# Mix order, exponential order, first output tiles, and all FFN ring loads on one queue in an eight-core RWKV block with two FFNs

## The edit

Seven edits:

- Mixes: blocks 3 and up make them in the order r, k, v, as block 0 does, and 24 of them over units 11 to 30 (before 11 to 34). Block 1's attention steps up to the mixes come one to two units sooner. Block 2 has its mixes and its k/v steps at other units.
- First output tiles: in the prologue the two first tiles of Wo are loaded after two and six of the eight key/value tiles (before: after all eight), and the sync queue's stores of weight copies start only when the second of them has landed.
- Exponential: at the end of stage w = 0, for blocks 2 and up, ScalarE runs the attention row with the last exponential ahead of evict_c (before: after the first half of it).
- evict_c: ScalarE takes three channels and VectorE five (before four and four); for blocks 0 and 1 both run it after up product 8 of the next stage (before after product 1).
- Splitting of the scales: before, VectorE did it whole in the prologue and ScalarE copied the pieces into srt at up products 10 to 15 of the first stage; now VectorE does it in ten steps at up products 18 to 27 of that stage, directly into srt.
- Ring loads: every wF tile is loaded by the GpSimd queue, in all blocks.
- Transposes: with no ring loads between them on the sync queue, turn_c of rows 2 and 3 are issued one behind the other.

```diff
--- before.py
+++ after.py
@@ -72,8 +72,8 @@
                     r=[0] * 8, t=[0] * 8, o=[0] * 8, nw=0, zb=0, tb=0, sums=0, fr=[0] * 8,
                     add=[0] * 4, x=0)
     if b == 1:
-        return dict(bn=[1, 2, 3, 4], rs=5, z=[6, 6, 7, 7], tr=9,
-                    mix=[9 + n // 2 for n in range(16)] + [17 + 2 * c for c in range(8)],
+        return dict(bn=[0, 1, 2, 3], rs=4, z=[5, 5, 6, 6], tr=7,
+                    mix=[7 + n // 2 for n in range(16)] + [17 + 2 * c for c in range(8)],
                     k=[16 + 2 * c for c in range(8)], v=[17 + 2 * c for c in range(8)],
                     r=[32 + c // 4 for c in range(8)], t=[32 + c // 4 for c in range(8)],
                     o=[34 + i // 2 for i in range(8)], nw=38, zb=38, tb=41, sums=42,
@@ -84,17 +84,19 @@
              fr=[base + 35 + i + 2 * (i // 4) for i in range(8)],
              add=[base + 34 + j for j in range(4)], x=base + 39)
     if b == 2:
-        p.update(bn=[2, 3, 4, 5], rs=9, z=[10] * 4, za=[11] * 4, tr=14,
-                 mix=[14 + n for n in range(16)] + [64 + 2 * c for c in range(8)],
+        ku = [28, 29, 31, 32, 34, 35, 37, 38]
+        p.update(k=ku, v=[u + 1 for u in ku], bn=[2, 3, 4, 5], rs=9, z=[10] * 4, za=[11] * 4, tr=14,
+                 mix=[14 + 3 * n // 4 for n in range(16)] + [70 + c for c in range(8)],
                  r=[84 + 3 * c for c in range(8)], t=[84 + 3 * c for c in range(8)])
     else:
         p.update(bn=[0, 1, 2, 3], rs=5, z=[6, 6, 7, 7], za=[7, 7, 8, 8], tr=11,
-                 mix=[11 + n for n in range(24)],
+                 mix=[11 + 5 * n // 6 for n in range(24)],
                  r=[48] * 3 + [64 + 2 * (c - 3) for c in range(3, 8)],
                  t=[64, 64] + [65 + 2 * (c - 3) if c > 3 else 65 for c in range(2, 8)])
     return p
 
 
+MIX_ORDER = [(0, 1, 2) if b in (1, 2) else (2, 0, 1) for b in range(NB)]
 PLAN = [plan_of(b) for b in range(NB)]
 
 
@@ -117,9 +119,10 @@
 
 
 def mix_count(b, s, c):
-    return 24 * b + 8 * ((s + 1) % 3 if b == 0 else s) + c + 1
-
-
+    return 24 * b + 8 * MIX_ORDER[b].index(s) + c + 1
+
+
+TURN_ACT, TURN_DVE = (0, 1, 2), (4, 5, 6, 3, 7)
 O_ORDER = [(hf, j) for hf in range(2) for j in range(TT)]
 
 
@@ -186,7 +189,6 @@
         c_sc = [sem(f"c_sc{w}") for w in range(2)]
         ldF = [sem(f"ldF{i}") for i in range(NF)]
         ldA = [sem(f"ldA{i}") for i in range(NA)]
-        rlF = [sem(f"rlF{i}") for i in range(NF)]
         rlA = [sem(f"rlA{i}") for i in range(NA)]
         ldH = [sem(f"ldH{i}") for i in range(8)]
         stF = [sem(f"stF{i}") for i in range(NF)]
@@ -197,7 +199,7 @@
         p_trA, p_kv, p_r, p_o = sem("p_trA"), sem("p_kv"), sem("p_r"), sem("p_o")
         p_trB, p_fr, d_trA = sem("p_trB"), sem("p_fr"), sem("d_trA")
         p_up, p_q, p_dn, p_sc = sem("p_up"), sem("p_q"), sem("p_dn"), sem("p_sc")
-        a_ew0, a_ew, a_srt = sem("a_ew0"), sem("a_ew"), sem("a_srt")
+        a_ew0, a_ew = sem("a_ew0"), sem("a_ew")
         a_lnA, a_rsA, a_evA, a_u = sem("a_lnA"), sem("a_rsA"), sem("a_evA"), sem("a_u")
         a_ek0, a_ek, a_ln, a_rc = sem("a_ek0"), sem("a_ek"), sem("a_ln"), sem("a_rc")
         a_tr, a_evB, a_fr, a_up = sem("a_tr"), sem("a_evB"), sem("a_fr"), sem("a_up")
@@ -231,20 +233,13 @@
         def scales_in(w):
             return TC[0:96, 2048 * w:2048 * (w + 1)].bitcast(F32)
 
-        def split_scales(w, i):
-            return (bb if w else ek)[i][0:96, :].bitcast(BF16)
-
-        cast_n, load_n, store_n = [0] * NF, [0] * NF, [0] * NF
+        load_n, store_n = [0] * NF, [0] * NF
         ring = []
         for n in range(FALL):
             i = n % NF
             before = store_n[i]
-            if cast_here(n):
-                cast_n[i] += 1
-                landed = ldF[i], 16 * cast_n[i]
-            else:
-                load_n[i] += 1
-                landed = rlF[i], 16 * load_n[i]
+            load_n[i] += 1
+            landed = ldF[i], 16 * load_n[i]
             if stored_here(n):
                 store_n[i] += 1
             ring.append((wF[i], landed[0], landed[1], 16 * before, 16 * store_n[i]))
@@ -484,13 +479,13 @@
                     if m == 0 and w == 0 and i == 0:
                         pe.wait_ge(v_TB, 8 * b + 8)
                     if m == 0 and w == 1 and b < 2 and i == 0:
-                        pe.wait_ge(a_evC, 8 * b + 8)
-                        pe.wait_ge(v_evC, 8 * b + 8)
+                        pe.wait_ge(a_evC, 6 * b + 6)
+                        pe.wait_ge(v_evC, 10 * b + 10)
                     if m == 0 and w == 1 and b >= 2:
-                        if k < 4:
-                            pe.wait_ge(a_evC, 8 * b + 4 + k + 1)
+                        if k in TURN_ACT:
+                            pe.wait_ge(a_evC, 6 * b + 3 + TURN_ACT.index(k) + 1)
                         else:
-                            pe.wait_ge(v_evC, 8 * b + k + 1)
+                            pe.wait_ge(v_evC, 10 * b + 5 + TURN_DVE.index(k) + 1)
                     o = 1024 * (m % 2) + 128 * k
                     ins = pe.matmul(ps[m % 4][:], tile[:, o:o + 128], src[:, 512 * k:512 * (k + 1)],
                                     start=(i == 0), stop=(i == KT - 1))
@@ -561,7 +556,7 @@
                         down(pos, 1, q, j)
                     if (b, w) == (1, 0) and j == 1:
                         pe.wait_ge(c_sel, 16)
-                        pe.wait_ge(a_srt, 6)
+                        pe.wait_ge(v_sc, 11)
                     if (b, w) == (1, 0) and j > 1:
                         for u in range(4):
                             scale(j - 2, u)
@@ -632,7 +627,7 @@
                 evict_turned(b, "A", G1, B1, 2, p_trA, a_evA)
                 for n in range(16 if b in (1, 2) else 24):
                     yield p["mix"][n]
-                    mix(b, (n // 8 + 2) % 3 if b == 0 else n // 8, n % 8)
+                    mix(b, MIX_ORDER[b][n // 8], n % 8)
                 if b == 0:
                     for c in range(KT):
                         gate_tanh(b, c)
@@ -709,7 +704,7 @@
             def evict_c(b, last):
                 act.wait_ge(d_trC3 if last else d_trC, 16 * (b + 1) if last else 48 * (b + 1))
                 o, n = (384, 128) if last else (0, 384)
-                for c in range(4):
+                for c in TURN_ACT:
                     h = turned_of(b)[:, 512 * c + o:512 * c + o + n]
                     act.activation(out=h, in_=h, func=AF.Identity, scale=vcol(G3, c),
                                    bias=vcol(B3, c)).then_inc(a_evC, 1)
@@ -750,28 +745,21 @@
                     else:
                         act.activation(out=h, in_=ps[m % 4][:], func=AF.Silu,
                                        bias=vcol(FB1, m)).then_inc(a_up, 1)
-                    if pos == 0 and 10 <= m < 16:
-                        v, i = divmod(m - 10, 3)
-                        act.wait_ge(v_sc, 11)
-                        act.activation(out=srt[32 * i:32 * (i + 1), v * D:(v + 1) * D],
-                                       in_=split_scales(v, i)[32 * i:32 * (i + 1), :],
-                                       func=AF.Copy).then_inc(a_srt, 1)
                     if pw == 0 and m % 3 == 2 and m < 12:
                         between(pb, m // 3)
                     if pw == 1 and 4 <= m < 8:
                         final(pb, m - 4)
                     rows.to(pos, m)
-                    if pw == 0 and pb < 2 and m == 1:
+                    if pw == 0 and pb < 2 and m == 8:
                         evict_c(pb, False)
                         evict_c(pb, True)
                 rows.to(pos, 43)
                 if w == 0:
                     for j in range(TT):
                         rstd_c(b, j)
-                        if j == 3 and b >= 2:
-                            evict_c(b, False)
                         rows.to(pos, 44 + j)
                     if b >= 2:
+                        evict_c(b, False)
                         evict_c(b, True)
                 elif b == NB - 1:
                     rows.to(pos, 44)
@@ -1054,7 +1042,7 @@
             def evict_c(b, last):
                 ve.wait_ge(d_trC3 if last else d_trC, 16 * (b + 1) if last else 48 * (b + 1))
                 o, n = (384, 128) if last else (0, 384)
-                for c in range(4, KT):
+                for c in TURN_DVE:
                     h = turned_of(b)[:, 512 * c + o:512 * c + o + n]
                     ve.tensor_scalar(out=h, in0=h, scalar1=vcol(G3, c), scalar2=vcol(B3, c),
                                      op0=OP.mult, op1=OP.add).then_inc(v_evC, 1)
@@ -1079,6 +1067,21 @@
                 newton("D", p, q, (v_agD, 4 * b + q), v_rsD)
                 ve.wait_ge(v_rsD, ve_done)
                 minus_mean("D", p, q, v_nD)
+
+            def split_scales(w, i):
+                sf, rows_in = scales_in(w), 96 - 32 * ((i + 1) // 2)
+                t = srt[0:rows_in, D * w:D * (w + 1)]
+                if i == 0:
+                    ve.wait_ge(c_sc[w], 48)
+                    if w:
```

(67 more changed lines are left out.)

## The computation

```python
xn = ln(x); xp = shift(xn)                       # shift: the row before
k = (xn*mix_k + xp*(1-mix_k)) @ Wk               # v and r alike, r through a sigmoid
wkv: a = ew*a + exp(k)*v ; b = ew*b + exp(k) ; out = a / (b + 1e-8)     # along the rows
x1 = x + r * wkv @ Wo
yn = ln(x1); yp = shift(yn)
kk = square(relu((0.5*yn + 0.5*yp) @ Wfk))       # first FFN, 1024 -> 4096
x2 = x1 + sigmoid(yn @ Wfr) * (kk @ Wfv)         # 4096 -> 1024
x3 = layernorm(x + x2)
h  = ln(x3)
w1, w2 = (q - 128) * scales                      # int32 weights, scales per 128 rows
x4 = x3 + 0.5 * (silu(h @ w1 + b1) @ w2 + b2)    # second FFN
out = layernorm(x3 + x4)
```

## Baseline

| | |
|---|---|
| time, median of 3 runs | 2534.52 us |
| profiled execution | 2539.7 us, span 2538.2 us on its slowest core |
| TensorE (PE) busy | 2400.0 us (95%), 11008 matmuls |
| VectorE (DVE) busy | 1230.5 us (48%) |
| ScalarE (ACT) busy | 849.5 us (33%) |
| GpSimd (POOL) busy | 204.4 us (8%) |
| DMA, hardware queue | 399.93 MB, 50.2% of 16 engines' span |
| DMA, software queue (issued by GpSimd) | 52.44 MB, 13.7% |
| ring loads: s_w, s_fk, s_fv by the sync queue | 224, 112 and 96 DMAs, 3.8, 4.8 and 3.2 us to landing |
| ring loads: wfv, q by the GpSimd queue | 32 and 32 DMAs, 8.0 and 10.2 us to landing |
| addition on GpSimd, 128x1024 f32 | 64 of them, 2357 and 2362 ns each |

### Its profile

How to read it: one execution, slowest core, us unless ns; L and a number is a source line. 1 busy time by engine, 2 the same in 40 slices (tenths; PEclk the granted TensorE clock), 3 DMA queues, 4 the chain that set the end, 5 groups by cost and what they waited for, 6 DMA issues and landing times.

```text
span 2538.2 us, 36993 instructions; the slowest of 8 cores (2512.3 to 2538.2 us)
## 1 busy us (share of the span) xinstructions
PE 2400.0 (95%) x11008; PEld 1079.2 (43%) x11008; DVE 1230.5 (48%) x2254; ACT 849.5 (33%) x1377; POOL 204.4 (8%) x168
## 2 busy tenths in 40 slices
PE   4689999889999999999999999999999999999898
PEld 2244444334444444444444444444444444444443
DVE  5677565665433563345622664336633466223303
ACT  5255144241222514144331524216142343313040
POOL 1020120020010001100011001100011000110010
PEclk9799999999999999999999999999999999999999
DMA  9989778999866655575546745556445655455443
GB/s 199 213 198 209 158 212 190 215 199 224 228 184 191 194 141 165 172 212 172 150 157 189 213 148 165 167 185 197 134 161 173 223 173 158 145 154 186 149 139 124
DMA packets 203720, 454.71 MB, mean 179 GB/s; under 512 B 98128, under 2 KB 98128, under 8 KB 203536
## 3 DMA queue, kind: packets, MB, share of 16 engines
q1 hardware_dynamic: 189136, 399.93, 50.2%
q0 software_dynamic: 14400, 52.44, 13.7%
HBM read 422.94 MB, written 60.82 MB: 191 GB/s over the span
## 4 chain that ended last, share of the span: by engine, by line
PE 82%; DVE 6%; DMA 5%; issue 3%; ACT 2%; SPq 1%; another core or an unknown queue 1%; DVEq 0%; ACTq 0%; POOLq 0%
PE ps L515 31%; PE ps L495 30%; PE ps L460 4%; PE ps L375 4%; PE ps L440 4%; PE ps L422 4%; PE ps L415 4%; DMA TC<-z 1%; PE ps L533 1%; SPq L1313 1%; DMA out<-acc 1%; DVE bsA L787 1%; DMA s_fv<-wF 1%; DMA x<-xcore 1%
## 5 line engine op out<-in xcount | busy, mean ns | idle before, releaser
L515 PE MATMUL ps<-wF,hid 128*128 128x512 bf16 x4096 | 917.0, 379 | 5.5 <-DMA wF<-wfv 4.0
L515 PEld LDWEIGHTS ps<-wF,hid 128*128 128x128 bf16 x4096 | 400.3, 98 | 489.6 <-issue 7.5
L495 PE MATMUL ps<-TC,wF 128*128 128x512 bf16 x2048 | 462.2, 382 | 12.4 <-ACT TC L714 10.5
L495 PE MATMUL ps<-TB,wF 128*128 128x512 bf16 x2048 | 455.5, 381 | 6.2 <-ACT hid L749 5.7
L495 PEld LDWEIGHTS ps<-TC,wF 128*128 128x128 bf16 x2048 | 202.0, 99 | 259.9 <-issue 22.9
L495 PEld LDWEIGHTS ps<-TB,wF 128*128 128x128 bf16 x2048 | 200.4, 98 | 251.7 <-issue 14.6
L751 ACT ACTIVATE hid<-ps,vec 128x512 bf16<-128x512 f32 x256 | 175.8, 687 | 363.6 <-PE ps L495 363.2
L1068 DVE SCALAR_TENSOR_TENSOR acc<-acc,ps 128x512 f32<-128x512 f32 x64 | 43.7, 687 | 359.3 <-PE ps L515 359.3
L749 ACT ACTIVATE hid<-ps 128x512 bf16<-128x512 f32 x256 | 151.9, 594 | 188.7 <-PE ps L495 187.7
L1218 POOL TENSOR_TENSOR acc<-acc,b2q 128x1024 f32<-128x1024 f32 x32 | 75.4, 2357 | 1412.6 <-ACT acc L720 1412.6
L1120 DVE TENSOR_TENSOR hid<-hid 128x512 bf16<-128x512 bf16 x256 | 109.4, 432 | 89.2 <-ACT hid L749 88.5
(11 more groups left out here) (120 smaller groups left out, 1823.4 us busy)
## 6 DMA issues: line engine op xcount, KB each, us to landing
wF<-s_w SPq DMA_DIRECT2D x224, 512.0 KB, 3.8
wF<-s_fk SPq DMA_DIRECT2D x112, 512.0 KB, 4.8
wF<-s_fv SPq DMA_DIRECT2D x96, 512.0 KB, 3.2
wA<-s_kv SPq DMA_DIRECT2D x56, 512.0 KB, 4.5
x<-xcore SPq DMA_DIRECT2D x32, 512.0 KB, 7.7
wF<-wfv POOLq DMA_DIRECT2D x32, 512.0 KB, 8.0
wF<-q POOLq DMA_DIRECT2D x32, 512.0 KB, 10.2
s_w<-wF SPq DMA_DIRECT2D x32, 512.0 KB, 9.2
```

The source lines that it names most:

```text
L495: ins = pe.matmul(ps[m % 4][:], tile[:, o:o + 128], src[:, 512 * k:512 * (k + 1)], start=(i == 0), stop=(i == KT - 1))
L515: ins = pe.matmul(ps[j][:], hid[:, 512 * m + 128 * j:512 * m + 128 * (j + 1)], tile[:, 512 * u:512 * (u + 1)], start=(m == 0), stop=(m == 31))
```

## Timing with the edit

Run time went up by 4.0%.

The changed kernel is slower: 1.0398 times the kernel before, 95% interval 1.037 to 1.0425. Its profiled execution took 2630.13 us, with a span of 2628.6 us on core 7 (before 2538.2 us on core 5). The comparison rests on its executions of 2630.13 and 2641.74 us; two more, of 2794.55 and 2971.75 us, in which the cores of one or both dies showed a lower granted clock, are left out, as is one of 2848.78 us of the kernel before.

What follows compares the result with a forecast made beforehand. The prediction took TensorE to bound the kernel, busy for all but 138 us, so only idle time could be won: 15 + 4 + 9 + 5 - 5 = 28 us, giving 2506 us, range 2484 to 2530 us.

Steps and rivals of the forecast that it cites:

- The step that failed: Ring loads: moving the other loads to GpSimd costs nothing on the path while six tiles are ahead of TensorE.
- transposes freed of the ring loads on their queue: Sync queue: a gain, counted with mixes no longer waiting for output stores and a shorter last eviction; 5 us together.
- The strongest counter-case: Every block: GpSimd-queue loads stand behind 2.4 us additions and land late; about 2590 us; slower by over 2% 0.05.
- The output tile: Before block 0's first output step: loading the output-weight tile earlier removes a 17.0 us TensorE wait; counted 15 us.
- The DMA term: Blocks 0 and 1: engines often full, so starting the FFN sooner partly becomes waits for ring tiles; 5 us back.
- The mix: Block 1: scale copies leave ScalarE, mixes start earlier; 6 us, scale split may take 2 back; 4 in the sum.
- The exponential: Five TensorE waits, 18.3 us, behind eviction of turned columns: exponential first wins half, 9 us.

## Review

### Why the prediction was wrong

**The main cause of the outcome.** The kernel became 4% slower because ring loads from the GpSimd queue run beside the DMA transposes of the sync queue, which then take twice as long to land: 6.9 us instead of 3.4 (median, columns into TA). With the ring loads alone put back on the sync queue and all else left as changed, the kernel took 0.9984 times the time before and the transposes 3.5 us. With the ring loads alone moved in the old kernel it took 1.0462 times. With the loads left on the GpSimd queue but held back while transposes were in flight it took 1.0016 times, again with 3.5 us. And with the transposes on ScalarE's hardware queue and the ring loads on the sync engine's, the transposes took 5.5 us (TA) and 9.4 us (TC) and the kernel over 2710 us. So the software queue is not needed for it: both kinds of second queue that were tried, software and hardware, went with late transposes.

**The way from there to TensorE.** From block 2 on each block has three groups of four transposes, two into the tile TA for the attention part and one into TC between the two FFN stages, and ScalarE and VectorE must apply gamma and beta to the columns before they can go on. Both work in order. While ScalarE waits for the columns it does no Relu, and TensorE runs out of free PSUM banks for its products. TensorE's waits behind Relu, turned TA and turned TC rose from 19.5 us (10.5 for TC, 7.6 for Relu, 1.4 for TA) to 108.8 us. All its waits together rose from 128.4 to 195.4 us. The remaining 23.5 us of the 90.4 us between the two spans are TensorE's own busy time at a mean granted clock of 0.966 instead of 0.980. Waits had a part in that too: behind one of 5.32 us the granted clock was 0.50 for 3.4 us, and between 600 and 2500 us, where the late transposes are, it was 0.97 against 0.99 before. How much of the 23.5 us is due to waits was not worked out.

**What one queue did.** On one queue, issued in order, the ring loads stood behind a group of transposes. In one group of the kernel before, the four were issued between one ring load at 1121.25 us and the next at 1128.41 us, and 7.4 us passed from the first issue to ScalarE's eviction. On two queues three ring loads started before the same group had landed, and it took 12.3 us. The Trainium skill, page "DMA: Bandwidth & Descriptors", section "Queues, rings and completion order", states that each DMA engine takes turns between the queues that it has work for, a packet at a time. By that rule a transposed row waits for its turn behind packets of a 512 KB load. The trace agrees: while that group was in flight the engines were full both times, before with a share of 1.01 for the hardware queue alone (1.50 MB in 7.5 us), after with 0.57 for it and 0.45 for the software queue (1.43 and 1.56 MB in 12.4 us). The turns of single packets are not shown here.

**The step that failed.** The prediction said that moving the other loads to GpSimd costs nothing on the path while six tiles are ahead of TensorE. It asked only whether the moved loads would come late. They did not: TensorE waited 0.8 us for tiles from the bf16 copies. It did not ask what the moved loads would do to the transfers they left behind; it even counted "transposes freed of the ring loads on their queue" among its gains. They landed in 6.9 us instead of 3.4. The prediction quoted a chain with 6.32 us of transposes in it, so their landing was known to be on the path. And the profile before already held a warning: of the four transposes into TC in block 1, the one issued at 498.4 us, behind four cast loads that GpSimd had issued between 494.69 and 497.27 us, took 13.1 us to land, the other three 3.8 to 6.4 us. With GpSimd's loads held back, these four landed in 3.0 to 4.6 us. After 600 us, when there were no casts, the median before was 3.2 us.

**The strongest counter-case, judged.** The prediction's case for a slower kernel, that loads stand behind GpSimd's additions and land late, named the right side and the right edit, but the wrong mechanism: no such wait is in the trace. Its 2590 us was closer than the forecast of 2506 us, by another road.

**The gains, term by term.** With the ring loads back on the sync queue the other edits could be read by themselves, and they won nothing; 28 us had been forecast for the whole change. The waits below are those of core 0, whose mean granted clock was 0.98 in that execution and in the one before.

- The output tile, forecast 15 us: right as far as it goes. The FFN of block 0 began at 134.66 us after, at 152.96 us before. But two thirds of it were given back within block 1. On core 0, with the ring loads on the sync queue, the first transposes of block 2's attention started 15.5 us sooner than before (350.1 against 365.6 us), and those between block 1's two FFN stages only 4.9 us sooner (479.1 against 484.0 us).
- The DMA term, forecast 5 us back: about right, as a part of that loss. The wait for the first FFN's cast second-layer weights went from 2.7 to 9.4 us on core 0.
- The mix, forecast 4 us after the scale split: the 5.3 us wait on core 0 went, and a wait for block 1's last mixes of 4.7 us came. That the scale split on VectorE caused it was not tried.
- The exponential, forecast 9 us: this term failed. The wait of 12.1 us on core 0 went, but the wait for the turned TC rose from 11.1 to 30.0 us. Without the one long wait for TC of the last block (10.9 us before, 12.4 with the ring loads on the sync queue), the exponential and TC together cost 12.3 us before and 17.6 us now. The transposes end the wait either way; to serve the exponential first moved it from the exponential's line to TC's. The order of the exponential was not undone by itself, so the new split of the eviction, three channels and five, may have a part in it.
- Transposes freed of the ring loads on their queue, mixes that no longer wait for output stores and a shorter last eviction, forecast 5 us together: this term failed too. In the changed kernel the transposes landed later. Nor did the wait at the last eviction shrink with the ring loads back on the sync queue, by the 10.9 and 12.4 us above.

By line, 32.1 us of waits went and 33.8 us came on core 0, and the ratio was 0.9984.

### What to carry to other kernels

A queue that carries both bulk loads and small transfers on the critical path is also a schedule: its order keeps the bulk away from the small ones. Before loads are moved to another queue, look up which transfers stay behind and who waits for them; if the move is wanted all the same, hold the loads while those transfers are in flight, which here brought 1.0398 times the time before back to 1.0016. And when a wait stands behind two things, look at which of them lands last before counting the gain of reordering the other.

### What the runs showed of the hardware

Transposes slowed down with either kind of neighbour: with the ring loads in the software queue 6.9 us, with transposes and ring loads in two hardware queues 5.5 us for TA and 9.4 us for TC, with the ring loads in the transposes' own queue 3.4 to 3.5 us (TA). The issue of a transpose into TA grew too, from a median of 1.26 us to 1.54 us with the ring loads in the software queue.

The granted TensorE clock differed between cores of one execution. With the ring loads back on the sync queue, between 120 and 290 us, cores 4 to 7 ran at 0.82 and cores 0 to 3 at 0.96 to 0.98, with 1.00 the level of 2.4 GHz. Core 0 and core 4: the stretch and its length, busy time of TensorE, its weight loads, VectorE, ScalarE and GpSimd, each with its count; then the granted clock, the DMA share and GB/s.

```profile
120.00:290.00 170.00, 162.72 (x763) 73.25 (x762) 114.39 (x192) 64.11 (x107) 18.48 (x30) 0.98 0.88 206
...
120.00:290.00 170.00, 168.03 (x663) 71.49 (x675) 102.79 (x168) 65.59 (x105) 16.07 (x26) 0.82 0.81 189
```

Core 4 finished 100 matmuls fewer in the stretch although TensorE was busier there. Such stretches fell on other cores in other executions, and in the kernel before, on this chip, the cores that ended last in the runs of 2554 to 2559 us had a mean clock of 0.97, where the others, and those of the run of 2534 us, had 0.98 or 0.99. In the steps of 25 us from 125 to 275 us the clock of cores 4 to 7 was a steady 0.81, neither the 2.4 nor the 1.2 GHz level, with TensorE busy for 22.7 us or more of each 25. The Trainium skill, page "TensorE: Matmul & The Clock Gate", section "Seeing it yourself", states that a peak-current limiter can hold a whole die at 13/16, or 81%, of the 2.4 GHz. The 0.81 agrees; that the whole die takes part does not always agree: in the execution with the ring loads moved alone only cores 2 and 3 were low. What lets one execution have the stretch and another not stays open.
